# Two weight tiles beside x at the start of a masked projection, with other orders of masks, evictions and banks

**Profile.** How to read it: one execution, slowest core, us unless ns; L and a number is a source line. 1 busy time by engine, 2 the same in 40 slices (tenths; PEclk the granted TensorE clock), 3 DMA queues, 4 the chain that set the end, 5 groups by cost and what they waited for, 6 DMA issues and landing times.

```text
span 991.3 us, 12974 instructions; the slowest of 8 cores (983.7 to 991.3 us)
## 1 busy us (share of the span) xinstructions
PE 902.5 (91%) x4066; PEld 409.4 (41%) x4148; DVE 592.7 (60%) x712; ACT 403.8 (41%) x580; POOL 253.1 (26%) x203
## 2 busy tenths in 40 slices
PE   0356999999999999999999998999999999999990
PEld 0112444444444444444444444444444444444440
DVE  2349975544545555543499696593849374755653
ACT  1114454555555555434430333525243342416375
POOL 0000034333333333334489992000000000000000
PEclk9667999999999999999999999999999999999996
DMA  8999999999999999996452623938475563826278
GB/s 266 343 337 345 328 342 343 341 338 344 341 336 343 345 340 335 341 305 214 167 183 64 198 103 109 308 117 276 138 240 169 175 231 118 290 60 215 88 292 340
DMA packets 54101, 250.44 MB, mean 253 GB/s; under 512 B 7952, under 2 KB 24336, under 8 KB 26896
## 3 DMA queue, kind: packets, MB, share of 16 engines
q1 hardware_dynamic: 44528, 181.43, 54.5%
q10 hardware_dynamic: 9504, 68.16, 20.1%
HBM read 224.40 MB, written 16.78 MB: 243 GB/s over the span
## 4 chain that ended last, share of the span: by engine, by line
PE 74%; DMA 9%; issue 6%; DVE 5%; ACT 4%; SPq 2%; DVEq 0%; ACTq 0%
PE ps L773 43%; PE ps L813 30%; DMA ring<-w 4%; DMA hbuf<-xk 3%; SPq L261 2%; DMA ring<-pk 2%; DVE hbuf L389 1%; ACT ring L752 1%; DMA xbuf<-ring 1%; DVE xbuf L455 1%; ACT ring L671 1%; ACT ring L685 1%; DVE ring L429 0%; DVE bmr L350 0%; ACT ring L625 0%
## 5 line engine op out<-in xcount | busy, mean ns | idle before, releaser
L773 PE MATMUL ps<-xbuf,ring 128*128 128x512 bf16 x2007 | 454.0, 386 | 60.2 <-ACT ring L625 25.1
L813 PE MATMUL ps<-ring,hbuf 128*128 128x512 bf16 x2007 | 442.4, 380 | 4.9 <-DVE esum L418 2.8
L773 PEld LDWEIGHTS ps<-xbuf,ring 128*128 128x128 bf16 x2048 | 202.3, 99 | 311.4 <-issue 78.0
L813 PEld LDWEIGHTS ps<-ring,hbuf 128*128 128x128 bf16 x2048 | 200.8, 98 | 245.5 <-issue 5.9
L350 DVE TENSOR_REDUCE bmr<-ring 128x2 f32<-128x2048 int32 x64 | 146.1, 2282 | 155.3 <-DMA ring<-mk 155.1
L640 ACT ACTIVATE ring<-ring,bm 128x512 bf16<-128x512 f32 x248 | 157.1, 709 | 130.9 <-DVE bm L352 55.2
L671 ACT CAST ring<-ring 128x2048 bf16<-128x2048 int32 x64 | 121.4, 1897 | 176.3 <-PE ps L813 120.1
L380 DVE TENSOR_SCALAR ring<-ring,shs 128x2048 int32<-128x2048 int32 x64 | 89.9, 1425 | 110.7 <-DMA ring<-pk 110.7
L313 POOL TENSOR_TENSOR acc<-acc,hbuf 128x512 f32<-128x512 f32 x64 | 76.6, 1197 | 188.7 <-DVE hbuf L373 188.7
L317 POOL TENSOR_TENSOR acc<-acc 128x512 f32<-128x512 f32 x64 | 82.3, 1286 | 159.0 <-ACT acc L648 157.3
L326 POOL TENSOR_TENSOR xbuf<-xbuf,hbuf 128x512 f32<-128x512 f32 x60 | 81.1, 1352 | 8.2
(11 more groups left out here) (39 smaller groups left out, 135.3 us busy)
## 6 DMA issues: line engine op xcount, KB each, us to landing
ring<-mk SPq DMA_DIRECT2D x64, 1024.0 KB, 13.4
ring<-pk ACTq DMA_DIRECT2D x64, 1024.0 KB, 7.0
ring<-w SPq DMA_DIRECT2D x62, 1024.0 KB, 13.1
hbuf<-xk SPq DMA_DIRECT2D x8, 2048.0 KB, 25.2
out<-ring SPq DMA_DIRECT2D x14, 1024.0 KB, 4.4
xbuf<-ring SPq DMA_DIRECT2D x256, 32.0 KB, 2.3
acc<-szb SPq DMA_DIRECT2D x8, 768.0 KB, 6.5
ring<-w SPq DMA_DIRECT2D x8, 256.0 KB, 19.8
```

Of the source, the lines that this page charges most:

```text
L773: i = e.matmul(ps[bank1(v, h)][:, 0:HW], wm_w(v, c), xt(h, c), start=(c == 0), stop=(c == C - 1), skip_group_check=True)
L813: i = e.matmul(ps[BANK2[j]][:, 0:HW], h_tok(h, v, j % 4), slab(v), start=(v == 0), stop=(v == C - 1), skip_group_check=True)
```

**Old kernel.**

| | before |
|---|---|
| median of 3 runs | 990.16 us (988.74 to 990.8) |
| the profiled execution's own time | 992.92 us |
| its span (slowest core, core 0) | 991.3 us |
| spans of the 8 cores | 983.7 to 991.3 us |
| TensorE busy | 902.5 us (91%) |
| VectorE busy | 592.7 us (60%) |
| ScalarE busy | 403.8 us (41%) |
| chain that ended last: TensorE / DMA / issue | 74% / 9% / 6% |

**Reference program.**

```python
# x: (2, 4096, 4096); weight, mask: 4096 x 4096, mask constant in blocks of 32 x 32
block_mask = mask.reshape(nb, 32, kb, 32).astype(float32).sum(axis=(1, 3)) > 0
x = layernorm(x + einsum('bsk,nk->bsn', x, weight * elem_mask))       # product 1
w = (unpack4(weight_packed) - zero_point) * scale                     # 4096 x 4096
x = layernorm(x + einsum('bsi,oi->bso', x, w) + bias)                 # product 2
```

**Change tried.** Tiles 0 and 1 are multiplied while x arrives: the pieces of w beside x hold both (`NV0 = 2`, 0.5 MB each, two places instead of three). Masks 0 to 3 are loaded first, masks 4 and 5 (of tile 2) ahead of the last piece of x. The weights of tile 2 come in four quarters with places of their own; from tile 3 on there are two pieces of 1 MB in three places as before. The reductions on VectorE stand in other places between the transposes (`regroup_x`), and the first eight evictions go half 0 of tiles 0 to 3, then half 1 (list `ev`); from tile 4 on banks are taken in the matching order. Reductions and multiplies of later tiles run fewer tiles ahead. The diff, cut; numbers of semaphore counts that follow from the above are left out:

```diff
-    NV0 = 1
+    NV0 = 2
...
+        ev = [(v, 0) for v in range(4)] + [(v, 1) for v in range(4)] + vh[8:]
+        ev_at = {a: k for k, a in enumerate(ev)}
...
         def bank1(v, h):
-            return (2 * v + h) % 8
+            if v < 4:
+                return 2 * v + h
+            return (0, 2, 4, 6, 1, 3, 5, 7)[idx(v, h) % 8]
+
+        def wchunk(v, j):
+            return NCG + j if v == NV0 else NCG + 4 + 2 * (v - NV0 - 1) + j
+
+        def w0_at(g):
+            return RB_WR + 4096 * (g % 2)
+
+        def w2_at(j):
+            return RB_WR + 8192 + 4096 * j
...
             def load_w0(g):
-                if g >= 3:
-                    e.wait_ge(s_wf, g - 2)
-                e.dma_start(out=f32_at(RB_WR + 8192 * (g % 3), 512 * NV0),
-                            in_=t_w0.ap()[g]).then_inc(q_w[g % 3], 16)
+                if g >= 2:
+                    e.wait_ge(s_wf, g - 1)
+                e.dma_start(out=f32_at(w0_at(g), 1024), in_=t_w0.ap()[g]).then_inc(q_w0[g % 2], 16)
+
+            def load_w_quarter(j):
+                e.dma_start(out=f32_at(w2_at(j), 1024), in_=t_w2.ap()[j]).then_inc(q_w2[j], 16)
 
             def load_w(v, j):
-                i = NCG + 2 * (v - NV0) + j
-                e.wait_ge(s_wf, i - 2)
+                i = 2 * (v - NV0 - 1) + j
+                e.wait_ge(s_wf, (NCG, NCG + 2, NCG + 4)[i] if i < 3 else NCG + 4 + i - 2)
...
             for g in range(NCG):
+                if g == NCG - 1:
+                    load_mask(2 * NV0)
+                    load_mask(2 * NV0 + 1)
                 load_x(g)
                 load_w0(g)
-            for v in range(NV0, C):
+            for j in range(4):
+                load_w_quarter(j)
+            for v in range(NV0 + 1, C):
                 load_mask(2 * v)
                 load_mask(2 * v + 1)
                 load_w(v, 0)
...
             for g in range(NCG):
+                if g == NCG - 1:
+                    reduce_mask(4)
+                    reduce_mask(5)
                 cast_x(g)
             regroup_x(0, 0)
-            reduce_mask(2)
-            reduce_mask(3)
             regroup_x(0, 1)
+            reduce_mask(6)
             regroup_x(0, 2)
-            reduce_mask(4)
-            reduce_mask(5)
+            reduce_mask(7)
             regroup_x(0, 3)
+            reduce_mask(8)
+            evict(0)
+            evict(1)
+            reduce_mask(9)
             regroup_x(1, 0)
-            reduce_mask(6)
-            reduce_mask(7)
-            evict(0)
+            evict(2)
             regroup_x(1, 1)
-            reduce_mask(8)
-            reduce_mask(9)
+            reduce_mask(10)
             regroup_x(1, 2)
+            reduce_mask(11)
+            evict(3)
             regroup_x(1, 3)
-            evict(1)
-            reduce_mask(10)
-            reduce_mask(11)
-            evict(2)
-            evict(3)
-            evict(4)
-            evict(5)
-            for u in range(1, C - 4):
-                if u > 2:
-                    evict(2 * u)
-                if u + 5 < C:
-                    reduce_mask(2 * (u + 5))
-                if u > 2:
-                    evict(2 * u + 1)
-                if u + 5 < C:
-                    reduce_mask(2 * (u + 5) + 1)
+            for k in range(4, 8):
+                evict(k)
+            reduce_mask(12)
+            reduce_mask(13)
+            for u in range(4, C - 4):
+                v = u + 3 if u < 10 else u + 4
+                evict(2 * u)
+                if u == 10:
+                    reduce_mask(2 * v - 2)
+                    reduce_mask(2 * v - 1)
+                if v < C:
+                    reduce_mask(2 * v)
+                evict(2 * u + 1)
+                if v < C:
+                    reduce_mask(2 * v + 1)
...
+            def mask_quarter(j):
+                e.wait_ge(s_bm, 2 * NV0 + 2)
+                e.wait_ge(q_w2[j], 16)
+                for b in range(4):
+                    src = f32_at(w2_at(j) + 1024 * b, 256).rearrange("p (c n) -> p c n", n=32)
+                    dst = bass.AP(ring_bf, 4096 * NV0 + 1024 * j + 32 * b,
+                                  [[40960, 128], [128, 8], [1, 32]])
+                    i = e.mul(dst, src, bm[:, 4 * NV0 + b: 4 * NV0 + b + 1])
+                i.then_inc(s_wf, 1)
...
             for cg in range(NCG):
                 mask_w0(cg)
-            for v in range(NV0, 5):
+            for j in range(4):
+                mask_quarter(j)
+            for v in range(NV0 + 1, 6):
                 mask_w(v)
-            for u in range(C - 5):
+            square(0)
+            square(1)
+            square(2)
+            mask_w(6)
+            for k in range(3, 8):
+                square(k)
+            mask_w(7)
+            for u in range(4, C - 4):
                 square(2 * u)
                 square(2 * u + 1)
-                if u + 5 < C:
-                    mask_w(u + 5)
+                mask_w(u + 4)
...
             def run1(v, h):
                 if v >= 4:
-                    e.wait_ge(s_ev, idx(v - 4, h) + 1)
+                    e.wait_ge(s_ev, idx(v, h) - 7)
                 for c in range(C):
-                    if h == 0 and c % 16 == 0:
-                        e.wait_ge(s_wf, NCG + 2 * (v - NV0) + c // 16 + 1)
+                    if h == 0:
+                        nc_ = 8 if v == NV0 else 16
+                        if c % nc_ == 0:
+                            e.wait_ge(s_wf, wchunk(v, c // nc_) + 1)
                     g1(v, c, h)
```

More of the change, by code:

```diff
@@ L31, in build_program @@
     t_w0 = nc.dram_tensor("w0", [NCG, 128, 512 * NV0], F32, kind="ExternalInput")
-    t_w1 = nc.dram_tensor("w1", [C - NV0, 2, 128, 2048], F32, kind="ExternalInput")
+    t_w2 = nc.dram_tensor("w2", [4, 128, 1024], F32, kind="ExternalInput")
+    t_w1 = nc.dram_tensor("w1", [C - NV0 - 1, 2, 128, 2048], F32, kind="ExternalInput")
     t_mk = nc.dram_tensor("mk", [C, 2, 128, 2048], I32, kind="ExternalInput")
@@ L163, in build_program, with wslot, wturn @@
         vh = sorted(((v, h) for v in range(C) for h in range(2)), key=lambda a: idx(*a))
+        ev = [(v, 0) for v in range(4)] + [(v, 1) for v in range(4)] + vh[8:]
+        ev_at = {a: k for k, a in enumerate(ev)}
+        NWC = NCG + 4 + 2 * (C - NV0 - 1)
         def bank1(v, h):
-            return (2 * v + h) % 8
+            if v < 4:
[7 more added lines that the diff above has]
+            return RB_WR + 8192 + 4096 * j
+        def wslot(v, j):
+            return (2 * (v - NV0 - 1) + j) % 3
+        def wturn(v, j):
+            return (2 * (v - NV0 - 1) + j) // 3
         BANK2 = (2, 4, 6, 1, 5, 7, 0, 3)
@@ L175, in build_program @@
         q_m = [sem("q_mask%d" % i) for i in range(3)]
+        q_w0 = [sem("q_w_beside_x%d" % i) for i in range(2)]
+        q_w2 = [sem("q_w_quarter%d" % i) for i in range(4)]
         q_w = [sem("q_w%d" % i) for i in range(3)]
@@ L230, in load_w0 @@
             def load_w0(g):
-                if g >= 3:
-                    e.wait_ge(s_wf, g - 2)
-                e.dma_start(out=f32_at(RB_WR + 8192 * (g % 3), 512 * NV0),
-                            in_=t_w0.ap()[g]).then_inc(q_w[g % 3], 16)
+                if g >= 2:
[3 more added lines that the diff above has]
+                e.dma_start(out=f32_at(w2_at(j), 1024), in_=t_w2.ap()[j]).then_inc(q_w2[j], 16)
             def load_w(v, j):
-                i = NCG + 2 * (v - NV0) + j
-                e.wait_ge(s_wf, i - 2)
+                i = 2 * (v - NV0 - 1) + j
+                e.wait_ge(s_wf, (NCG, NCG + 2, NCG + 4)[i] if i < 3 else NCG + 4 + i - 2)
                 e.dma_start(out=f32_at(RB_WR + 8192 * (i % 3), 2048),
-                            in_=t_w1.ap()[v - NV0, j]).then_inc(q_w[i % 3], 16)
+                            in_=t_w1.ap()[v - NV0 - 1, j]).then_inc(q_w[i % 3], 16)
             def load_rows(n):
@@ L306, in _, with add_stats @@
             e.wait_ge(s_az, 1)
-            def add_stats(i):
-                v, h = vh[i]
-                e.wait_ge(s_ev, i + 1)
+            def add_stats(k):
+                v, h = ev[k]
+                e.wait_ge(s_ev, k + 1)
                 if v > 0:
-                    e.wait_ge(s_as, idx(v - 1, h) + 1)
+                    e.wait_ge(s_as, ev_at[v - 1, h] + 1)
                 e.tensor_tensor(acc_s(h), acc_s(h), ht(h, v), ALU.add).then_inc(s_as, 1)
-                e.wait_ge(s_sq, i + 1)
+                e.wait_ge(s_sq, k + 1)
                 if v > 0:
-                    e.wait_ge(s_aq, idx(v - 1, h) + 1)
-                e.tensor_tensor(acc_q(h), acc_q(h), sqb(i), ALU.add).then_inc(s_aq, 1)
+                    e.wait_ge(s_aq, ev_at[v - 1, h] + 1)
+                e.tensor_tensor(acc_q(h), acc_q(h), sqb(k), ALU.add).then_inc(s_aq, 1)
             def add_centered(h, v):
@@ L367, in regroup_x, with evict @@
                 e.transpose(bass.AP(h_i, o, pat), bass.AP(x_i, o, pat)).then_inc(s_rt, 1)
-            def evict(i):
-                v, h = vh[i]
-                e.wait_ge(s_g1, i + 1)
```

(37 more changed lines are left out.)

**Effect.** The edit hardly moved the run time (-0.23%).

The changed kernel took 987.41 us (median of 15 runs) against 989.8 us for the kernel before on the same chip: a ratio of 0.9977, 95% interval 0.9966 to 0.9987, by the ratio 2.3 us less (1.3 to 3.4). Ratios, and means over executions, leave out those in a slow state, in which the cores of one die showed a lower granted clock and the time was some 90 to 180 us longer. Its profiled execution took 987.27 us, with a span of 985.7 us on the slowest core.

A forecast was written before the change was run, and what follows sets the result against it. DMA at about 337 GB/s bounds the head, then TensorE running without a break. Later x against tile 1 done beside it and no reduction behind x for tile 2 nets 2 to 4 us gained: 987.6 us, range 985.0 to 991.2.

The forecast's parts named there:

- a second weight tile multiplied while x arrives: Head of product 1: tile 1's 64 matmuls are done beside x, before TensorE starts to run unbroken.
- tile 2 needing no mask reduction behind x: Behind x: the old wait held a transpose, two reductions at 2.24 us and multiplies; tile 2 starts at 95 to 98.
- the extra bytes ahead of the last x piece: Head: eight 0.25 MB pieces of w and four 1 MB masks, 6.3 MB, 18.5 us; last x piece lands near 87.3.
- tile 3 starting at 110 to 112 us: After tile 2: tile 3 needs mask 7, behind transposes and a reduction, reduced at 107.3, plus half of 5.02 us of multiplies.
- the start of tile 4 before: Kernel before: tile 4 starts at about 128.1 us, three tiles after 83.53; 124 to 126 after the change, 2 to 4 gained.
- everything behind shifts with TensorE: After tile 4's start: the 2 to 4 us gained there carries through to all that follows.
- mask 11 would be reduced near 136 us: Ahead of tile 5: mask 11 is reduced near 136 us and tile 5 wanted near 138, so little is left over.
- The way to the other side: Tiles 5 and 6: VectorE brings masks 10 to 13 late, TensorE waits some 3 us at each, 993 us; slower had 0.21.

**Why the prediction was right.**

The forecast was 987.6 us; 987.41 was measured. Point by point:

- **The main cause.** The prediction counted on two things together: a second weight tile multiplied while x arrives, and tile 2 needing no mask reduction behind x. The runs put most of the gain on the second: two masks loaded and reduced ahead of the last piece of x instead of behind it. Alone, in the kernel before, this gave 991.08 us against 992.41 on a second chip (ratio 0.9981, 0.9970 to 0.9992); the whole change had 0.9977 on the first. Taken out of the changed kernel it left a ratio of 0.9992, with an interval that includes no gain (0.9980 to 1.0004). These intervals overlap. The median core's span on the second chip tells them apart: 988.6 us before, 987.4 with the masks ahead alone, 988.3 for the changed kernel without it, 986.5 with it and with two later reductions moved up. So masks ahead are worth 1.8 of 2.1 us there, or some 1.4 of 1.7 without the 0.4 that the trace gives those two reductions.
- **How it acts.** In the trace, loading the two masks ahead delays VectorE's cast of the last piece of x to bf16 by 6.3 us and makes all that follows in product 1 7.8 us shorter: behind that piece, two reductions and the waits for their masks put 8.1 us between the cast and the first transpose of x; ahead of it, they fill time in which VectorE waited for x.
- **The second tile.** It puts some 12.6 to 13.0 us of loads ahead of the last cast, and 12.7 us less follow; 13.8 us of matmuls are what it moves beside x. The changed kernel without masks ahead gained 0.3 us on the median core. With masks ahead, the second tile, the new orders and the earlier reductions add about 0.9 us together; no run tells the tile's share of it.
- **What it costs.** I put the extra bytes ahead of the last x piece at 6.3 MB and 18.5 us, by 337 GB/s (exactly 18.7; the eighth piece of w is issued behind that piece, and without it the sum is 6.0 MB and 17.9). The cast of the last piece moved from 67.7 to 86.6 us on the median core, 18.9 us.
- **What it gives.** I had tile 3 starting at 110 to 112 us, held by the reduction of mask 7 behind three transposes and another reduction, and tile 4 at 124 to 126. Tile 3 began at 110.0 to 111.2 us on the cores that had to wait for it (by 0.2 to 0.8 us), and tile 4 at 123.5 on core 5 (137.99 less a wait of 0.64 and 64 matmuls of 0.216).
- **What was mis-sized: the start of tile 4 before.** I took 128.1 us, three tiles of 64 matmuls after 83.53, from 193 matmul records in 44.83 us. Records are missing, so more than 193 had run: the page before has 2007 matmuls on that line beside 2048 weight loads. A run without gaps after the change has 1632 matmuls in 352.40 us, 0.2159 each. Counted back with that from the end of product 1 on core 0 (516.70, less 28 tiles of 13.82 us and 2.65 us of other matmuls) tile 4 began at 127.1, 1.0 us earlier than I took it. The Trainium skill, in "TensorE: Matmul & The Clock Gate", section "Wait — 56ns, not 53.3ns?", gives 215.7 ns from start to start for 512 columns at full clock; the trace agrees, with 215.9 ns.
- **What did not all arrive.** I said that everything behind shifts with TensorE, and also that mask 11 would be reduced near 136 us with tile 5 wanted near 138. It was ready at 135.1 on core 5, the first half of its weights some 2.5 us later, and TensorE waited 0.5 to 0.7 us at tile 5 on six of eight cores. With the mis-sized start this explains why 1.6 us (median core) to 2.7 us (slowest core) arrived at the end of product 1, at and below the low end of the 2 to 4 that I forecast.
- **What was luck.** The forecast is only 0.2 us off, but the gain is known to about 1 us either way, and two of its errors cancel in part: the start of tile 4 was put too late by 1.0 us before the change and, on core 5, by 0.5 to 2.5 us after it.
- **The way to the other side.** I feared 3 us at each of tiles 5 and 6 from late masks, 993 us in all. That chain exists but is short: the wait at tile 5 is 0.7 us at most, and none follows at tile 6. Reducing masks 7 and 11 one transpose earlier took both waits away, left one of 0.90 us at tile 6 on one core, and gave 0.4 us in the trace, nothing that the times could show.
- **What I had not weighed.** The order of banks and evictions, half 0 of the first four tiles ahead of half 1, was not run alone, but the change cannot do without it: VectorE's last transpose of x now ends at 140.5 us instead of 124.3 (median core), and with the banks in the old order TensorE waited 8.0 to 8.7 us at tile 4 and the kernel took 1000.22 us (ratio 1.0081).
- **A rival that the trace settles.** The gain of the change is not TensorE's clock. After it all eight cores begin their unbroken run at the lower clock (granted share 0.69 to 0.85 from 90 to 100 us), as seven of eight did before (0.62 to 0.66 from 75 to 90 us), and the run took 1.9 to 3.0 us longer than 0.2159 us a matmul would give, against 1.6 to 2.8 before. With the masks ahead alone in the kernel before it is part of the gain: there four of eight cores were at full clock from 98 to 103 us and needed 1.4 to 1.8 us less to the end of product 1 than the others.

**What to carry to other kernels.**

Where a stage starts behind the last piece of a load, look at what the next engine has to do between that piece and the first result that is waited for; small work that needs other data belongs ahead of the piece, in time in which that engine waits anyway, even though its bytes push the piece back. Compare the price of the bytes (here 6.3 us for 2 MB) with what they take off behind the piece (here 7.8 us); only the difference is gained. The same holds for work moved beside the load: the second tile's own 4 MB took about as long as it saved. When such a list grows, whatever frees buffers at its end (here the evictions of half 1) must be checked against the first reuse of those buffers.

**What the runs showed of the hardware that was not expected.**

- A wait cost more than its length where TensorE's clock fell in it: with the old order of banks, behind a wait of 8.0 to 8.7 us, 1664 matmuls took 360.7 to 362.1 us, where 0.2159 us each would be 359.3, so 1.4 to 2.8 us more. Core 0's granted clock was 1.00 ahead of the wait, 0.66 in the 5 us behind it, then 1.00 again.
- The one core whose clock was full (1.00 from 75 to 90 us) when tile 1 started in the kernel before went from that start to the end of product 1 in 432.6 us; a core that started within 0.1 us of it at half clock (0.66) took 433.7. So the lower clock cost 1.2 us there. With the masks ahead alone, behind a wait of 1.5 to 2.5 us at tile 2, 1824 matmuls took 393.8 us on three cores at a share of 1.00 from 98 to 103 us, and 395.5 on four at 0.66 to 0.77: 1.7 us.
- The same kernel took 989.8 us on one chip and 992.41 on another, and with the same loads ahead of it the last piece of x was cast 1.9 us later on the second (88.5 against 86.6 us).
